# Attention and hop stage of a two-layer graph transformer: the order of one period on five engines

### What does this kernel compute?

```python
def _L0_gnn_ref(x, adj_matrix, edge_attr_matrix, ...):
    nx = _ln(x, ln1_g, ln1_b)
    q, k, v = heads(nx @ wq + bq), heads(nx @ wk + bk), heads(nx @ wv + bv)      # 8 heads of 32
    bias = jnp.where(adj_matrix > 0, 0.1 * edge_attr_matrix * adjf, -jnp.inf)[:, None]
    attn = jax.nn.softmax(jnp.einsum('bhqd,bhkd->bhqk', q, k) / np.sqrt(HD) + bias, axis=-1)
    x1 = x + (merge(jnp.einsum('bhqk,bhkd->bhqd', attn, v)) @ wo + bo)
    return x1 + jax.nn.gelu(_ln(x1, ln2_g, ln2_b) @ w1 + b1, approximate=False) @ w2 + b2

def _L1_gnn_ref(x, adj, ...):
    qh, kh, vh = heads(x @ Wq.T + bq), heads(x @ Wk.T + bk), heads(x @ Wv.T + bv)
    scores = jnp.where(adj == 0, MASK_VAL, jnp.einsum('bhnd,bhmd->bhnm', qh, kh))
    pros = jax.nn.softmax(scores, axis=-1)
    z = vh
    for _ in range(4):
        z = 0.9 * jnp.einsum('bhnm,bhmd->bhnd', pros, z) + 0.1 * vh
    y = x + merge(z)
    return (y - mu) / jnp.sqrt(var + LN_EPS) * gamma + beta
```

### What does the change do?

The order of the pieces within a period.

Every piece is the same as before; the order of the pieces in a period is another one on TensorE, ScalarE, VectorE and GpSimd, in both stages. Where a piece moves across the border of a period its index moves by one (`project(t + 1, 7)` at the end of period t becomes `project(t, 7)` at the head of the next), and the hop stage has one period more for that reason. Beside the rotation these are the moves:

- Attention, TensorE: `project` 7 goes between `weigh` 2 and `weigh` 3; `transpose_probs` 3 goes ahead of `weigh` 1.
- Attention, VectorE: `residual` goes ahead of `mask_round` 6, the split of the MLP weights behind `mask_round` 7; `take_attention` 0 and `values` 0 go ahead of `invert_sums` 6; `mask_round` 2 goes ahead of `take_attention` 1; `values` 1 behind `mask_round` 1 and ahead of it; the two halves of the low split, `take_attention` 2, `add_output` and the first inversions are mixed otherwise.
- Attention, ScalarE: `exponentials` 4, 5 and 6 go later between the copies of projections and probabilities (2, 3, project 2, 4, project 3, copy 0, 5, copy 1, project 4, copy 2, project 5, copy 3, 6, 7).
- Attention, GpSimd: `root` goes from behind `normalise_round` 7 to behind `normalise_round` 3 of the following group, the last step of `mask` ahead of `normalise_round` 0.
- Hop, TensorE: `forward` of hop 1 of one pair now stands next to hop 3 of the other, and hop 3 next to hop 1, hop 2 next to hop 0, hop 0 next to hop 2; each `back` comes behind some other piece.
- Hop, ScalarE, VectorE, GpSimd: `copy_hop`, `take_hop`, `keep_round`, the exponentials, the low split (now late in the period, right ahead of the next one's `mask_round` 2) and `mask` in GpSimd follow that order.

The diff, cut to the orders of TensorE and of VectorE in attention, and of TensorE in the hop stage:

```diff
@@ -557,6 +557,10 @@
                         project(0, chunk, first=True)
 
                     for t in PERIODS:
+                        if 0 <= t < GROUPS:
+                            project(t, 7)
+                        if 0 <= t - 1 < GROUPS:
+                            weigh(t - 1, 3)
                         if t == GROUPS + 1:
                             pe.wait_ge(pt_copied, GROUPS * SLOTS - 1)
                             mlp_up(0, 2)
@@ -617,9 +621,9 @@
                         if 1 <= t + 1 < GROUPS:
                             project(t + 1, 5)
                         if 0 <= t < GROUPS:
+                            transpose_probs(t, 3)
+                        if 0 <= t < GROUPS:
                             weigh(t, 1)
-                        if 0 <= t < GROUPS:
-                            transpose_probs(t, 3)
                         if 1 <= t + 1 < GROUPS:
                             project(t + 1, 6)
                         if 0 <= t + 1 < GROUPS:
@@ -628,10 +632,6 @@
                             fold_mlp_shift()
                         if 0 <= t < GROUPS:
                             weigh(t, 2)
-                        if 0 <= t < GROUPS:
-                            weigh(t, 3)
-                        if 0 <= t + 1 < GROUPS:
-                            project(t + 1, 7)
 
                 @block.scalar
                 def _(act):
...
@@ -895,60 +895,54 @@
                     values(0, 0)
 
                     for t in PERIODS:
-                        if 0 <= t - 1 < GROUPS:
-                            invert_sums(t - 1, 7)
-                        if 0 <= t < GROUPS:
-                            mask_round(t, 1)
+                        if 0 <= t < GROUPS:
+                            mask_round(t, 2)
                         if 0 <= t - 1 < GROUPS:
                             take_attention(t - 1, 1)
-                        if 0 <= t < GROUPS:
-                            values(t, 1)
-                        if 0 <= t < GROUPS:
-                            mask_round(t, 2)
                         if 0 <= t < GROUPS:
                             mask_round(t, 3)
                         if 0 <= t < GROUPS:
                             invert_sums(t, 0)
                         if 0 <= t - 2 < GROUPS:
                             add_output(t - 2, 1)
-                        if 0 <= t < GROUPS:
-                            invert_sums(t, 1)
                         if 1 <= t + 1 < GROUPS:
                             split_low_half(dve, t + 1, 0, hi_ready, lo_ready)
                         if t + 1 == GROUPS:
                             split_low_half(dve, 0, 0, m_hi_ready, m_lo_ready)
+                        if 0 <= t < GROUPS:
+                            invert_sums(t, 1)
+                        if 0 <= t - 1 < GROUPS:
+                            take_attention(t - 1, 2)
                         if 1 <= t + 1 < GROUPS:
                             split_low_half(dve, t + 1, 1, hi_ready, lo_ready)
                         if t + 1 == GROUPS:
                             split_low_half(dve, 0, 1, m_hi_ready, m_lo_ready)
+                        if 0 <= t - 1 < GROUPS:
+                            add_output(t - 1, 0)
+                        if 0 <= t < GROUPS:
+                            invert_sums(t, 2)
+                        if 0 <= t < GROUPS:
+                            mask_round(t, 4)
+                        if 0 <= t < GROUPS:
+                            invert_sums(t, 3)
+                        if 0 <= t < GROUPS:
+                            mask_round(t, 5)
                         if t == 0:
                             dve.wait_ge(fold_ready, 1)
                             nc.vector.tensor_tensor(b1_folded[:, :], wo_bank[:, 0:MC], cols[:, COLS["b1"]],
                                                     ALU.add).then_inc(b1_ready, 1)
                         if 0 <= t - 1 < GROUPS:
-                            take_attention(t - 1, 2)
-                        if 0 <= t - 1 < GROUPS:
-                            add_output(t - 1, 0)
-                        if 0 <= t < GROUPS:
-                            invert_sums(t, 2)
-                        if 0 <= t < GROUPS:
-                            mask_round(t, 4)
-                        if 0 <= t < GROUPS:
-                            invert_sums(t, 3)
-                        if 0 <= t < GROUPS:
-                            mask_round(t, 5)
-                        if 0 <= t - 1 < GROUPS:
                             take_attention(t - 1, 3)
+                        if 1 <= t + 1 < GROUPS:
+                            residual(t + 1)
+                        if 0 <= t < GROUPS:
+                            mask_round(t, 6)
                         if 0 <= t < GROUPS:
                             invert_sums(t, 4)
+                        if 0 <= t < GROUPS:
+                            mask_round(t, 7)
                         if 0 <= t < KH + MC:
                             split_mlp_weights((t,))
-                        if 0 <= t < GROUPS:
-                            mask_round(t, 6)
-                        if 1 <= t + 1 < GROUPS:
-                            residual(t + 1)
-                        if 0 <= t < GROUPS:
-                            mask_round(t, 7)
                         if 1 <= t + 2 < GROUPS:
                             normalise(t + 2)
                         if t + 2 == GROUPS:
@@ -961,13 +955,19 @@
                         if t + 3 == GROUPS:
                             mlp_norm_stats(dve, 0)
                         if 0 <= t < GROUPS:
+                            take_attention(t, 0)
+                        if 1 <= t + 1 < GROUPS:
+                            values(t + 1, 0)
+                        if 0 <= t < GROUPS:
                             invert_sums(t, 6)
-                        if 0 <= t < GROUPS:
-                            take_attention(t, 0)
-                        if 1 <= t + 1 < GROUPS:
-                            values(t + 1, 0)
                         if 0 <= t + 1 < GROUPS:
                             mask_round(t + 1, 0)
+                        if 0 <= t < GROUPS:
+                            invert_sums(t, 7)
+                        if 0 <= t + 1 < GROUPS:
+                            mask_round(t + 1, 1)
+                        if 0 <= t + 1 < GROUPS:
+                            values(t + 1, 1)
 
 
         def mlp_phase():
...
@@ -1187,7 +1187,7 @@
                     return g * 8 + (8 if par else 16)
 
 
-                PERIODS = range(-2, GROUPS + 2)
+                PERIODS = range(-2, GROUPS + 3)
 
 
                 @block.sync
...
@@ -1371,46 +1371,58 @@
 
                     for t in PERIODS:
                         if 0 <= t - 1 < GROUPS:
-                            back(t - 1, 0, 1)
-                        if 0 <= t - 1 < GROUPS:
-                            transpose_probs(t - 1, 5)
+                            back(t - 1, 0, 0)
+                        if 1 <= t + 1 < GROUPS:
+                            project(t + 1, 0)
+                        if 0 <= t - 2 < GROUPS:
+                            back(t - 2, 1, 2)
+                        if 1 <= t + 1 < GROUPS:
+                            project(t + 1, 1)
+                        if 0 <= t - 1 < GROUPS:
+                            transpose_probs(t - 1, 4)
+                        if 0 <= t - 1 < GROUPS:
+                            forward(t - 1, 0, 1)
                         if 0 <= t - 2 < GROUPS:
                             forward(t - 2, 1, 3)
                         if 0 <= t - 1 < GROUPS:
-                            forward(t - 1, 0, 2)
+                            transpose_probs(t - 1, 5)
+                        if 0 <= t + 1 < GROUPS:
+                            project(t + 1, 2)
+                        if 0 <= t - 1 < GROUPS:
+                            back(t - 1, 0, 1)
                         if 0 <= t - 1 < GROUPS:
                             transpose_probs(t - 1, 6)
-                        if 0 <= t + 1 < GROUPS:
-                            project(t + 1, 2)
                         if 0 <= t - 2 < GROUPS:
                             back(t - 2, 1, 3)
                         if 0 <= t - 1 < GROUPS:
                             transpose_probs(t - 1, 7)
+                        if 0 <= t + 1 < GROUPS:
+                            project(t + 1, 3)
+                        if 0 <= t < GROUPS:
+                            scores(t, 1)
+                        if 0 <= t - 1 < GROUPS:
...
@@ -1424,20 +1436,8 @@
                             forward(t, 0, 0)
                         if 0 <= t - 1 < GROUPS:
                             forward(t - 1, 1, 2)
-                        if 0 <= t < GROUPS:
-                            back(t, 0, 0)
                         if 0 <= t + 1 < GROUPS:
                             project(t + 1, 7)
-                        if 0 <= t < GROUPS:
-                            forward(t, 0, 1)
```

(168 more changed lines are left out.)

66 lines of the change are left out of this document (5 added, 61 removed).

### What does the profiler show before the change?

One profiled execution on the slowest core, in us unless ns is written; L12 is line 12 of the kernel. 1 busy time (PEld: TensorE's weight loads), 2 busy tenths in 40 slices (PEclk: granted clock), 3 DMA queues, 4 the chain that ended last, 5 costly groups with the idle time before them and its releaser, 6 DMA issues.

```text
span 1239.9 us, 36883 instructions
## 1 busy us (share of the span) xinstructions
PE 1187.5 (96%) x13372; PEld 1027.4 (83%) x13372; DVE 1004.0 (81%) x3874; ACT 812.7 (66%) x2787; POOL 632.0 (51%) x551
## 2 busy tenths in 40 slices
PE   6899999999998999999999999799999999999985
PEld 6677877777786899999999999688888888888874
DVE  6888888888885776776677675579999999999996
ACT  1788888898987222222222222688998888888883
POOL 5777778777763121121121121266666666666663
PEclk9899999999999999999999999999999999999999
DMA  5001011010000100000000000000010001001001
GB/s 200 27 27 53 27 30 51 27 53 27 28 2 2 43 0 0 0 0 0 0 0 0 0 0 10 9 11 28 28 37 28 28 34 39 28 27 37 20 20 44
DMA packets 15179, 31.78 MB, mean 26 GB/s; under 512 B 1584, under 2 KB 4400, under 8 KB 15024
## 3 DMA queue, kind: packets, MB, share of 16 engines
q1 hardware_dynamic: 12336, 25.96, 6.1%
q10 hardware_dynamic: 2688, 3.81, 0.9%
HBM read 21.38 MB, written 8.39 MB: 24 GB/s over the span
## 4 chain that ended last, share of the span: by engine, by line
PE 84%; DVE 8%; DMA 4%; issue 2%; ACT 2%; POOL 0%; DVEq 0%; POOLq 0%; SPq 0%; ACTq 0%
PE bank L1043 15%; PE bank L182 14%; PE bank L221 11%; PE bank L1340 10%; PE bank L230 6%; PE bank L1350 5%; PE bank L243 5%; PE bank L1331 4%; DMA xin<-x_in 4%; PE bank L518 4%; PE bank L479 3%; PE bank L492 3%; PE bank L214 2%; DVE stats L746 1%; PE bank L174 1%
## 5 line engine op out<-in xcount | busy, mean ns | idle before, releaser
L1073 ACT ACTIVATE hid<-bank,b_folded 128x512 f32<-128x512 f32 x128 | 88.3, 691 | 252.6 <-PE bank L182 252.6
L673 ACT ACTIVATE probs<-probs,least 128x128 f32<-128x128 f32 x512 | 198.5, 394 | 45.9 <-DVE least L775 45.8
L1252 POOL TENSOR_TENSOR h_probs<-h_probs,shares 128x512 f32<-128x512 f32 x128 | 133.3, 1042 | 177.0 <-DVE shares L1594 175.6
L1469 ACT ACTIVATE h_probs<-h_probs,h_least 128x128 f32<-128x128 f32 x512 | 198.7, 399 | 5.1 <-DVE h_least L1582 5.1
L393 POOL TENSOR_TENSOR probs<-probs,a_shares 128x512 f32<-128x512 f32 x128 | 132.4, 1045 | 55.7 <-DVE a_shares L802 55.5
L1043 PE MATMUL bank<-w_hi,hid_hi 128*128 128x256 f32 x512 | 146.5, 286 | 1.8 <-DVE hid_lo L1095 1.8
L1043 PE MATMUL bank<-w_hi,hid_lo 128*128 128x256 f32 x512 | 145.5, 284 | 0.0
L1043 PE MATMUL bank<-w_lo,hid_hi 128*128 128x256 f32 x512 | 145.4, 284 | 0.0
L1093 DVE CAST hid_hi<-hid 128x512 fp32r<-128x512 f32 x128 | 84.9, 663 | 73.9 <-ACT hid L1073 73.9
L1340 PE MATMUL bank<-h_probsT,z 128*32 128x128 f32 x4096 | 130.2, 276 | 4.0 <-DVE z L1608 3.0
L156 POOL TENSOR_SCALAR var_eps<-moments 128x4 f32<-128x4 f32 x16 | 3.7, 229 | 241.0 <-DVE moments L151 240.9
(11 more groups left out here) (139 smaller groups left out, 3533.1 us busy)
## 6 DMA issues: line engine op xcount, KB each, us to landing
xin<-x_in SPq DMA_DIRECT2D x16, 512.0 KB, 3.6
out<-y SPq DMA_DIRECT2D x32, 256.0 KB, 2.0
adj_sb<-adj_in SPq DMA_DIRECT2D x16, 256.0 KB, 3.8
h_adj_sb<-adj_in SPq DMA_DIRECT2D x16, 256.0 KB, 2.8
acts<-w ACTq DMA_DIRECT2D x2, 1024.0 KB, 11.4
rows<-vec_rows ACTq DMA_DIRECT2D x1, 640.0 KB, 6.6
acts<-wq ACTq DMA_DIRECT2D x1, 256.0 KB, 4.7
acts<-wk ACTq DMA_DIRECT2D x1, 256.0 KB, 5.0
```

The costliest lines, as they stand in the source:

```text
L673: last = nc.scalar.activation(probs[pair][:, j, h, :], probs[pair][:, j, h, :], ACT.Exp, scale=-1.0, bias=least[pair][:, j, h:h + 1], accu ...
L1073: nc.scalar.activation(hid[m % RING][:, :], bank[m % RING][:, :], ACT.Gelu, bias=b1_folded[:, m:m + 1]).then_inc(gelu_done, 1)
L1252: nc.gpsimd.tensor_tensor(part, part, shares[slot % 2][:, :, :].unsqueeze(3) .broadcast_to([128, PAIR, KH, N]), ALU.mult).then_inc(normali ...
L1469: last = nc.scalar.activation(probs[pair][:, j, h, :], probs[pair][:, j, h, :], ACT.Exp, scale=-1.0, bias=least[pair][:, j * H + h:j * H + ...
```

### How long did it take before?

| what | before |
|---|---|
| median of three runs (lowest, highest) | 1241.59 us (1241.16, 1241.62) |
| the profiled execution: its own time | 1241.87 us |
| the profiled execution: its span in the trace | 1239.9 us |
| TensorE busy, share of the span | 1187.5 us, 96% |
| VectorE busy | 1004.0 us, 81% |
| ScalarE busy | 812.7 us, 66% |
| GpSimd busy | 632.0 us, 51% |
| chain that ended last, by engine | TensorE 84%, VectorE 8%, DMA 4%, issue 2%, ScalarE 2% |

### Faster or slower?

Run time went up by 0.57%.

| | before | after |
|---|---|---|
| median of six runs each (lowest, highest) | 1239.41 us (1236.21, 1241.62) | 1246.61 us (1246.08, 1248.62) |
| the profiled execution, its span | 1241.87, 1239.9 us | 1248.62, 1246.7 us |
| TensorE busy | 1187.5 us | 1188.4 us |
| VectorE busy | 1004.0 us | 1022.6 us |
| GpSimd busy | 632.0 us | 642.9 us |

The change made the kernel slower by 7.2 us: ratio 1.0057, 95% interval 1.0041 to 1.0073. The two lowest rows say where: attention ends 7.7 us later, the MLP takes as long as before, and from there to the end it is 462.7 instead of 463.6 us. VectorE is busy 18.6 us longer for the same instructions.

A forecast was written before the change was run, and what follows sets the result against it. Both changed stages were taken as bound by TensorE. Shorter attention wait -6, `weigh` units apart +3, hop pairing -3 sum to -6 us, or 1235.6 us; range 1228 to 1246 us.

The forecast's parts named there:

- The wait in attention: Attention, TensorE: most of the third `weigh`'s wait for `attT_lo` goes, about 0.4 us in some 15 periods, 6 us gained.
- The third and fourth `weigh` apart: Attention, TensorE: the last two `weigh` units, no longer together, lose 0.2 us a period, 3 us.
- The hop stage: Hop, TensorE: two single forward products become one more pair, about 0.2 us a period, 3 us gained; no new wait.
- The way to slower that was named: Hop, TensorE: q projection or a hop's `back` waits 0.6 us a period, 10 us over 16 periods; about 1246 us.

### Why was the prediction wrong?

Forecast was a gain of 6 us, to 1235.6; measured was a loss of 7.2 us, to 1246.6.

**The main cause.** The change moved VectorE's split of the MLP weights from ahead of `mask_round` 6 to right ahead of `normalise`. That puts `normalise` 1.1 us later against GpSimd: its first instruction now runs beside a step of GpSimd's mask and the next two beside a multiplication each, and its four instructions take 3.49 instead of 1.97 us; the low part of the split, beside the step of the mask, takes 0.84 instead of 0.43 us. TensorE's third `weigh`, whose PSUM bank comes free at the end of that chain on VectorE, waits 1.4 instead of 0.4 to 0.6 us in each of eight periods. With the split alone put back ahead of `residual`, the changed kernel took 1231.5 us instead of 1246.6; with the split alone moved, the kernel before took 1249.9 instead of 1241.4; and with nothing moved but GpSimd's multiplications held until `normalise` was done, the changed kernel took 1231.7.

**The wait in attention: the step that failed.** The prediction forecast 6 us from a shorter wait of the third `weigh`, because the load of `xin`, for which VectorE waits ahead of it, would come earlier. The load did come earlier: VectorE's wait for it, 10.0 us in 240 us of attention, is gone. But the sum had only TensorE's waits and its switches between kinds of product; that VectorE's own instructions could take longer at a new place it put at nothing, without a reason. Moved by 1.1 us against GpSimd, they cost 1.9 us a period more, against 0.77 us that the load gave back. The prediction named the new place of the split only as something that no longer delays the load, and did not look at what runs on GpSimd at that time. With the split ahead of `residual` again, this part of the forecast comes true: no wait for the low attention part from 100 to 280 us, TensorE busy 59.97 of 60 us, and the kernel 9.9 us faster than before the change. The size was laid out wrongly all the same: the wait before the change is not 0.4 us in some 15 periods, but 2.1 us in each of the first two, 0.4 to 0.6 in eight, 1.7 in one of the last six and none in the other five.

The Trainium skill (SBUF — State Buffer, SBUF: two separate sides) has a rule for this pair of engines: an instruction of VectorE that is in a two-port performance mode, or that has two inputs in SBUF while GpSimd reads SBUF, contends with GpSimd for one shared pair of ports, and whichever of the two starts first keeps the pair to its end while the other stands still. The three slow `normalise` instructions agree with it, ending 0.15 to 0.16 us after the GpSimd instruction beside each; the profile does not show their mode. The low part of the split, with two inputs in SBUF, does not agree: it ended at 213.98 us, while GpSimd's instruction beside it, which had started first, went on to 214.58. Nor does one of the four `normalise` instructions before the change, which took 0.40 us and began and ended within the same step of the mask.

**The third and fourth `weigh` apart.** The prediction charged 0.2 us a period for the projection set between TensorE's last two `weigh` units, 3 us. In the last periods, where the MLP weights are all split and nothing waits, the period is 22.21 us against 21.84 before the change, and with TensorE's attention order alone put back it was 21.84 again. So the order costs 0.37 us a period: the term was mis-sized, and is nearly twice what was charged. What was left out is probably the change of kind behind a `weigh`, of which the new order has one more: the weight load of the output product, which now follows one, stood idle for 0.2 us 21 times in 240 us, before the change 11 times. No run separates that part.

**The hop stage.** Forecast were 3 us less from pairing two single forward products. Over eleven repeated periods the period went from 27.05 us to a mean of 26.98, and the stretch from the last down projections to the end from 463.6 to 462.7 us: about 1 us. The mechanism is there, in the repeated periods all forward products now stand in pairs of 1.95 us, but of 0.2 us a period about a third came. Where the rest went is open.

**The way to slower that was named** was an operand that comes late in the full hop stage. Of that there is a trace, three waits of 0.2 us in 300 us, and no more. The loss came from attention.

### What carries over to other kernels?

A duration in a profile belongs to the place where it was measured. When an order is set anew, look for the VectorE instructions that read and write SBUF alone, and ask what GpSimd runs at their new time; a shift of 1 us can cost more than the wait that it removes. Not all of them suffer: VectorE's statistics (`BATCH_NORM_STATS2`) took 0.41 us beside a GpSimd multiplication and without one. A wait on the engine that has slack can be cheaper than the collision: here GpSimd stood idle 1.2 us in each of the periods with the split, and the changed kernel became 15 us faster.

### What was not expected of the hardware?

- One 128x256 fp32 scale-and-shift of VectorE takes 0.40 us with GpSimd idle, and 0.83, 1.12 and 1.38 us in a row beside three GpSimd instructions, a step of the mask and two multiplications.
- GpSimd's multiplication is hardly slower for it, 1.07 us beside `normalise` and 1.04 elsewhere.
- Another instruction of GpSimd is: the first step of its mask began 0.58 us behind VectorE's `residual`, which reads two tensors in SBUF, and took 2.42 us instead of 1.93. With the split put back it began 0.08 us ahead of `residual`; then it took 1.95 us, and `residual` 1.63 instead of 1.22.
- The mask instructions of VectorE, which read one tensor in PSUM and one in SBUF, show nothing of the kind: their median was 285 ns before and after.
